# Half steps one position later in a fused mixing and FFN kernel

## What was changed

The tables of places are shifted: each batch's first scan moves from position -1 (ahead of the first silu) to position 0 (behind the first silu and product), and the half steps up to the sixth follow; the last batch has its own three tables. The low halves of the next batch's input (`split_base`) move from the end of a rows stage to another place: those of rows stages 1 and 2 stand between `x1` and the mixing, that of the last rows stage stands at its start, behind `mix_first`. The same tables also place the work of ScalarE and GpSimd.

```diff
--- before.py
+++ after.py
@@ -32,12 +32,12 @@
 CHUNKS = ((0, 2), (2, 4), (4, 8), (8, 12), (12, 16))
 BY_ACT = (8, 9, 10, 11)
 BY_DVE = (14, 15)
-SCAN_AT = (-1, 1, 3, 5, 7, 9, 10, 11)
-WEIGH_AT = (0, 2, 4, 6, 8, 10, 11, 12)
-DIVIDE_AT = (2, 4, 6, 8, 10, 11, 12, 13)
-LAST_SCAN_AT = (-1, 2, 5, 8)
-LAST_WEIGH_AT = (0, 3, 6, 9)
-LAST_DIVIDE_AT = (1, 4, 7, 10)
+SCAN_AT = (0, 2, 4, 6, 8, 9, 10, 11)
+WEIGH_AT = (1, 3, 5, 7, 9, 10, 11, 12)
+DIVIDE_AT = (3, 5, 7, 9, 10, 11, 12, 13)
+LAST_SCAN_AT = (0, 3, 5, 7)
+LAST_WEIGH_AT = (1, 4, 6, 8)
+LAST_DIVIDE_AT = (3, 6, 8, 10)
 ROUND = float(2 ** 23)
 SEED_E = 0.0506
 
@@ -1163,7 +1163,7 @@
                 products(i)
             divide(3)
 
-            def rows(t, first=True, second=True, third=True, mixes=(None, None, None, None), start=None):
+            def rows(t, first=True, second=True, third=True, mixes=(None, None, None, None), start=None, middle=None):
 
 
                 c, c1, c2 = t % TC, (t - 1) % TC, (t - 2) % TC
@@ -1183,6 +1183,8 @@
                 if not first:
                     first_factor(r)
                 if first:
+                    if middle:
+                        middle()
                     v.wait_ge(s["x1_tanh_ready"], t + 1)
                     v.wait_ge(s["quotient_rows"], t + 1)
                     nc.vector.scalar_tensor_tensor(xf[:, c, :], y_bank(c), 1.0, xf[:, c, :], ALU.add, ALU.mult,
@@ -1279,11 +1281,8 @@
                         mix(b, j)
                 for c in range(TC):
                     rows(TC * b + c, second=c > 0, third=c > 1, mixes=mixing(b, PAIRS + c),
-                         start=lambda: mix_first(b, PAIRS + c))
-                    if c > 0:
-                        split_base(b + 1, splits(b, PAIRS + c - 1))
-                    if c == TC - 1:
-                        split_base(b + 1, splits(b, PAIRS + c))
+                         start=lambda: (mix_first(b, PAIRS + c), split_base(b + 1, splits(b, PAIRS + c - 1) if c == TC - 1 else [])),
+                         middle=lambda: split_base(b + 1, splits(b, PAIRS + c - 1) if 0 < c < TC - 1 else []))
                     if b == B - 1:
                         for i in ((0, 1), (2,), (), ())[c]:
                             ranges(i)
```

## The program it belongs to

```python
def mixing(r, k, v, w, u, time_emb):               # once for each layer
    tf = sigmoid(sum(time_emb))
    decay = exp(-exp(w)) * (0.5 + 0.5 * tf)
    ek, ekv = exp(min(k, 30)), exp(min(k, 30)) * v
    nf, df = forward_scan(ekv, decay), forward_scan(ek, decay)    # a = a * decay + x, along time
    nb, db = the same scans backward
    euk = exp(min(u + k, 30))
    num, den = nf + nb - ekv + euk * v, df + db - ek + euk
    return sigmoid(r) * num / max(den, 1e-8) * (0.8 + 0.2 * tf)

# x, side: (4, 512, 512)
base = mixing(x, side, side, w0, u0, cond)         # layer 0
gate, up = split(base @ dequant(gate_up).T)        # 512 -> 2 * 1408
y = (silu(gate) * up) @ dequant(down).T            # 1408 -> 512
x = x + y / rms(y)
base = mixing(x, side, side, w1, u1, cond)         # layer 1
x = x + base + spline(layernorm(base))             # one of 64 tiles of 8 channels is chosen for each row
```

## Where the time went without the edit

| what | before |
|---|---|
| time, median of 3 runs | 617.07 us (617.06 to 617.1) |
| the profiled execution's own time | 616.68 us |
| its span in the profile | 614.9 us |
| VectorE (DVE) busy | 506.5 us, 82% |
| TensorE (PE) busy | 409.6 us, 67% |
| GpSimd (POOL) busy | 364.2 us, 59% |
| ScalarE (ACT) busy | 326.5 us, 53% |
| chain that ended last, by engine | DVE 43%, issue 21%, POOL 12%, ACT 10%, PE 8% |

### Profiler output for the unedited kernel

One profiled execution on the slowest core, in us unless ns is written; L12 is line 12 of the kernel. 1 busy time (PEld: TensorE's weight loads), 2 busy tenths in 40 slices (PEclk: granted clock), 3 DMA queues, 4 the chain that ended last, 5 costly groups with the idle time before them and its releaser, 6 DMA issues.

```text
span 614.9 us, 6121 instructions
## 1 busy us (share of the span) xinstructions
PE 409.6 (67%) x1866; PEld 183.8 (30%) x1878; DVE 506.5 (82%) x712; ACT 326.5 (53%) x628; POOL 364.2 (59%) x299
## 2 busy tenths in 40 slices
PE   0000156767779678879957896998678789997800
PEld 0000022323234234333423342434233334453500
DVE  3999858999998788999977889998867776676587
ACT  2654525455556667445477663646865433357505
POOL 2474777777775636847547377645664364435136
PEclk9999997898899789989998999899798889998555
DMA  7400020000051020000100200000000000040004
GB/s 256 182 18 17 1 86 2 16 18 17 18 202 56 1 86 17 19 17 19 34 17 1 85 19 17 28 24 19 19 0 18 18 0 1 3 174 0 1 1 104
DMA packets 14513, 25.06 MB, mean 41 GB/s; under 512 B 3152, under 2 KB 3344, under 8 KB 14480
## 3 DMA queue, kind: packets, MB, share of 16 engines
q1 hardware_dynamic: 13040, 24.62, 11.4%
q0 software_dynamic: 1440, 0.04, 0.7%
HBM read 20.42 MB, written 4.24 MB: 40 GB/s over the span
## 4 chain that ended last, share of the span: by engine, by line
DVE 43%; issue 21%; POOL 12%; ACT 10%; PE 8%; POOLq 0%; DVEq 0%; ACTq 0%
DVE F L1034 10%; DVE G L1041 6%; DVE F L1050 3%; DVE ps L1058 3%; DVE G L1066 3%; DVE Tg L1268 2%; DVE Tg L1264 2%; POOL EU L428 2%; POOL G L430 2%; POOL G L426 2%; PE ps L885 2%; DVE ps L1086 1%; DVE wg_lo L1010 1%; ACT Tg L770 1%; PE ps L940 1%
## 5 line engine op out<-in xcount | busy, mean ns | idle before, releaser
L835 PE MATMUL ps<-base_hi,wg_hi 128*128 128x512 f16 x352 | 142.8, 406 | 87.9 <-DVE Tg L1264 50.2
L836 PE MATMUL ps<-base_lo,wg_hi 128*128 128x512 f16 x352 | 142.7, 406 | 0.0
L837 PE MATMUL ps<-base_hi,wg_lo 128*128 128x512 f16 x352 | 142.1, 404 | 0.0
L532 POOL TENSOR_TENSOR h_lo<-Tg,h_hi 128x512 f16<-128x512 f32 x44 | 52.0, 1182 | 112.2 <-ACT h_hi L788 112.0
L788 ACT ACTIVATE h_hi<-Tg 128x512 f16<-128x512 f32 x44 | 27.6, 628 | 117.8 <-DVE Tg L1268 117.8
L938 PE MATMUL ps<-wd_hi,h_hi 128*128 128x512 f16 x176 | 69.4, 394 | 26.3 <-DVE xf L1188 21.2
L1041 DVE TENSOR_TENSOR_SCAN G<-ps,F 128x512 f32<-128x512 f32 x64 | 78.9, 1275 | 1.1
L835 PEld LDWEIGHTS ps<-base_hi,wg_hi 128*128 128x128 f16 x352 | 36.2, 103 | 144.8 <-DVE Tg L1264 61.5
L419 POOL TENSOR_TENSOR ekv<-E,vs 128x512 f32<-128x512 f32 x32 | 40.7, 1270 | 52.8 <-ACT E L582 34.3
L940 PE MATMUL ps<-wd_hi,h_lo 128*128 128x512 f16 x176 | 69.0, 392 | 0.6
L939 PE MATMUL ps<-wd_lo,h_hi 128*128 128x512 bf16 x164 | 64.5, 393 | 0.0
(11 more groups left out here) (169 smaller groups left out, 887.9 us busy)
## 6 DMA issues: line engine op xcount, KB each, us to landing
kbuf<-in_kT SPq DMA_DIRECT2D x32, 256.0 KB, 3.1
xTb<-in_xT SPq DMA_DIRECT2D x4, 1024.0 KB, 5.1
z<-in_x SPq DMA_DIRECT2D x4, 1024.0 KB, 9.4
out<-z SPq DMA_DIRECT2D x16, 256.0 KB, 2.6
h_lo<-in_gu_pack SPq DMA_DIRECT2D x1, 704.0 KB, 6.6
xf<-in_gu_scale SPq DMA_DIRECT2D x1, 704.0 KB, 7.8
z<-in_dn_pack SPq DMA_DIRECT2D x1, 640.0 KB, 11.4
h_hi<-in_dn_scale SPq DMA_DIRECT2D x1, 640.0 KB, 11.9
```

The lines of the kernel that those rows point to most:

```text
L532: g.tensor_tensor(h_lo[:, j, :], Tg[:, j % 2, :], h_hi[:, j, :], ALU.subtract).then_inc(s["hidden_low"], 1)
L835: nc.tensor.matmul(dst, wg_hi[:, m, cols], base_hi[:, m, :], start=(m == 0), stop=False)
L836: nc.tensor.matmul(dst, wg_hi[:, m, cols], base_lo[:, m, :], start=False, stop=False)
L837: return nc.tensor.matmul(dst, wg_lo[:, m, cols], base_hi[:, m, :], start=False, stop=(m == CT - 1))
```

## Forecast, written ahead of the run

The prediction took VectorE's in-order queue as the bound, and in the last batch a chain crossing three engines. Sum: 617.1 - 9 (last batch) - 1.4 (seams) + 2 (batch 0) = 608.7 us, range 603 to 614.5.

## Measured

Change in run time: -2.3%.

The changed kernel takes 602.55 us (median of 4 runs, 602.25 to 603.06) against 617.09 us before (617.06 to 617.27): a ratio of 0.9768, 95% interval 0.9756 to 0.9779. That is 14.5 us off, where 8.4 had been forecast.

The account below looks back on a forecast made before the run.

Parts of the forecast that it names:

- The step that failed: Low halves of the next batch's input, at the seams: TensorE was said not to wait for them; no time credited.
- The reading of the old trace: Seam ahead of batch 1: TensorE has the first gate at 225.6 us; its next matmul waits 1.88 us for the silu.
- The last batch: Last batch's divisions on VectorE: four waits, 12.55 us in all, should mostly be filled; 9 us off.
- the fourth wait: Last batch, VectorE's 2.27 us wait ahead of the fourth division: may stay, since its products come last in either order.
- The seams ahead of batches 1 and 2: Silu goes ahead of the scan and a short tanh wait falls away: 0.7 us off each, 1.4 in all.
- VectorE's wait ahead of that silu: Seam ahead of batch 1: VectorE, empty from 223 us, waits some 3 us for the gate.
- Batch 0: Batch 0's start: GpSimd's product comes later, second scan starts some 9 us later; 2 us added.
- The case for slower: GpSimd holds batch 0 back by 7 us, last batch's divisions wait as before: about 622 us; slower had chance 0.08.

## Afterwards

### Why the prediction was right in sign and too small

**The main cause** of the 14.5 us is the new tables of places: with them alone the kernel took 607.78 us, 9.2 us less than before. In its trace 8.7 us come from the last batch, whose divisions no longer wait in VectorE's queue, and 1.2 from each of the seams ahead of batches 1 and 2, whose silu no longer stands behind a scan; batch 0 gives some of it back. **The second cause** is the move of the low halves: with it alone the kernel took 612.51 us, 4.5 less. The forecast, 608.7 us, is close to the tables alone; with the low halves the time falls to 602.55, just under the range of 603 to 614.5.

**The step that failed** was the sentence that the low halves (the second 16-bit part of the next batch's input) were not what TensorE waited for, from which they got no price: nothing instead of the 4.5 us that their move gives alone. It looked at TensorE only, and they cost time in two other places. In what follows x1 is the VectorE line that adds a rows stage's normed y to x, and a seam the stretch from a batch's fourth x1 to the next batch's first silu.

- In the rows stage behind the second x1, two subtractions ran on VectorE beside GpSimd, and the two engines slowed each other: 2.89 us for the pair instead of 1.28, and 1.71 us for GpSimd operations that otherwise take 1.26. GpSimd's queue is what the third x1 waits for (2.19 us before, 4.62 after). The move shortened the stretch from first to fourth x1 from 31.59 to 30.69 us in three batches, 2.7 us. With a copy of the two subtractions at the old place, read by nobody, the 1.71 us and the 31.58 us came back and the kernel took 606.52 us; with the pair itself put back 606.70 us. A VectorE operation that takes one input from PSUM (0.69 us, line 1095) ran beside a GpSimd operation of 1.26 us with no such loss. The Trainium skill, page "SBUF — State Buffer", sections "SBUF: two separate sides" and "Who interferes with whom", states that VectorE and GpSimd share a pair of ports under an exclusive lock, for which a VectorE operation with two SBUF inputs contends with a GpSimd operation that reads SBUF: whichever starts first has it for its whole length, and the other is blocked. The trace agrees: a subtraction that began 0.03 us ahead of a GpSimd operation kept its 0.68 us, and that operation took 1.77 us instead of 1.27; back to back, as with the pair, both sides took longer.
- The fourth low half stood between the last mixing and the first silu. With the old tables it stood in VectorE's queue ahead of the scan (0.75 us), and with the low halves moved alone each seam fell from 7.71 to 7.05 us. With the tables alone, TensorE's last quarter of the first gate waited for it, and the silu came 4.33 us behind the fourth x1 instead of 3.68. Either way it is some 2 us over three seams. The reading of the old trace was right for the seam ahead of batch 1, but there TensorE ran its first eight matmuls at half rate (granted clock 0.51) and arrived late; ahead of batch 3, at full rate, TensorE's timeline of the old kernel has a wait for the low half too:

```profile
460.98 0.39 PE L835 MATMUL ps<-base_hi,wg_hi 128*128 128x512 f16 x1 [0.48 <-DVE base_lo L1199]
```

  A wait that a trace doesn't show may be hidden behind something that need not come again.

**The last batch** was right: 9 us had been forecast for divisions that no longer wait. With the tables alone the seam ahead of it took 3.4 us less and its stage 5.3 us less, 8.7 together; the two go together, since the first scan moved from the seam into the stage. The mechanism shows in VectorE's idle time in that stage, which fell by 8.4 us in the changed kernel (22.6 to 14.2). All four waits ahead of the divisions are gone, 12.55 us, but not all of it is gained: the wait for GpSimd ahead of the batch's first x1 grew from 3.26 to 6.62 us. The prediction had said that the fourth wait may stay; it is gone, and the wait at x1 is 3.4 us longer. With only the divisions moved by one position in the old kernel their waits fell from 12.55 to 5.48 us and the time by 4.0 us to 613.00, so the waits did hold the batch back.

**The seams ahead of batches 1 and 2** had been put at 0.7 us each. By the tables alone it was 1.2 each: the silu comes 3.4 us earlier, and the stage behind it, into which the scan moved, is 2.2 us longer. VectorE's wait ahead of that silu, put at 3 us, was 1.56 us. This term was too small by half a microsecond a seam.

**Batch 0** had been put at 2 us of loss, because its first scan comes behind more work of GpSimd. The mechanism was right: the second scan starts 10 us later (9 forecast). The profile shows 2.3 us, and with batch 0 alone on the old tables the kernel took 601.42 us: a loss of 1.1 us by the medians, so the change would be better without its part in batch 0.

**The case for slower**, in which GpSimd holds up batch 0 and the last batch, did not come: the last batch's divisions wait for nothing in the changed kernel, and batch 0 lost 1.1 to 2.3 us where this case had 7.

### What to carry to other kernels

The price of an operation can depend on what another engine runs beside it: compare the duration of the same line in different places of the trace (2.89 and 1.28 us for the same two subtractions), and move the one that is free to move into a stretch where the other engine waits. An operation behind which its engine idles can still cost time, if it slows the engine that this idle time waits for. And when work is moved between fixed positions, measure stretches between marks: one difference per stretch shows at once what a move gives (4.0 us at the seam) and what it gives back (2.2 us in the stage).

### What the runs showed of the hardware

- VectorE subtractions of 128x512 with both inputs in SBUF and GpSimd operations of the same size cost each other time: 2.89 instead of 1.28 us for two of the first, 1.71 instead of 1.26 us for one of the second. Where both came back to back, both sides lost; a lone subtraction that began 0.03 us ahead of GpSimd's operation took its usual 0.68 us, and only GpSimd's operation was longer, 1.77 instead of 1.27 us.
- At a seam TensorE's granted clock was at its upper level (2.4 GHz, matmuls 0.22 us apart) in some cases and at its lower one (1.2 GHz, 0.43 us apart) for some eight matmuls in others, with the order of instructions there the same: in the profiled execution with the copy, batch 2's seam took 5.37 us from x1 to silu, those of batches 1 and 3 3.68. In the kernel before the clock fell ahead of batches 1 and 2 and not ahead of batch 3, and all three seams took 7.71 us: there the silu stood behind a scan, and the falls cost nothing. In the execution with the copy TensorE had idled ahead of the transposes of line 850 (line 849 in the other kernels) for 2.2 us where the clock then fell and for 1.8 and 1.7 us at the two other seams; but in the kernel before it fell ahead of batch 1 behind 0.9 us, and with the tables alone it stayed up behind 2.0 us, so this idle time alone does not decide it. What does is open; the one fall in the execution with the copy cost 1.7 us. The 1.4 us left open in the run with the first two low halves back would fit such falls in executions that were not profiled, but no trace shows it.
